# Block-diagonal keys for the cross-attention statistics, context projections at other places, paired 64-row tails in the first projection

**Trace summary.** One profiled execution on the slowest core, in us unless ns is written; L12 is line 12 of the kernel. 1 busy time (PEld: TensorE's weight loads), 2 busy tenths in 40 slices (PEclk: granted clock), 3 DMA queues, 4 the chain that ended last, 5 costly groups with the idle time before them and its releaser, 6 DMA issues. The chain is left out here.

```text
span 988.2 us, 15570 instructions; the slowest of 8 cores (980.2 to 988.2 us)
## 1 busy us (share of the span) xinstructions
PE 855.7 (87%) x5616; PEld 463.5 (47%) x5616; DVE 484.2 (49%) x978; ACT 444.5 (45%) x953; POOL 196.0 (20%) x431
## 2 busy tenths in 40 slices
PE   5999979999986899998699996899987989968986
PEld 3455433333331344444344442565655666645753
DVE  2444267888707677773644442413435322532522
ACT  0111206888857567661255555220652610282350
POOL 1000045767303001010645531001001000000100
PEclk9999956999995699997555555799999999689997
DMA  9100000000000000000700000202007050500000
GB/s 243 49 1 0 1 0 2 2 2 2 2 1 0 2 1 1 1 1 0 233 3 1 2 1 1 91 16 83 1 1 232 4 141 2 148 1 1 1 1 14
DMA packets 10138, 31.81 MB, mean 32 GB/s; under 512 B 2768, under 2 KB 6384, under 8 KB 9296
## 3 DMA queue, kind: packets, MB, share of 16 engines
q1 hardware_dynamic: 9776, 29.34, 10.0%
q10 hardware_dynamic: 288, 1.48, 0.6%
HBM read 30.48 MB, written 0.33 MB: 31 GB/s over the span
## 5 line engine op out<-in xcount | busy, mean ns | idle before, releaser
L1622 DVE TENSOR_REDUCE max_all<-units 128x4 f32<-128x1024 f32 (+1 forms) x160 | 149.3, 940 | 60.5 <-PE units L1492 59.2
L1594 ACT ACTIVATE l0s_statistics_E<-units,scalars 128x512 f32<-128x512 f32 x160 | 105.4, 688 | 23.3 <-PE units L1507 22.4
L1879 ACT ACTIVATE l0s_apply_E<-units,scalars 128x1024 f32<-128x1024 f32 x80 | 87.4, 1117 | 32.5 <-PE units L1796 32.5
L1173 PE MATMUL units<-l0s_wqkv_sb,project_turned 128*128 128x320 f32 (+1 forms) x288 | 96.1, 463 | 1.5 <-DVE project_turned L1024 1.5
L1594 ACT ACTIVATE l0c_statistics_E<-units,scalars 120x512 f32<-120x512 f32 (+1 forms) x96 | 57.2, 617 | 48.0 <-PE units L1507 46.8
L1507 PE MATMUL units<-l0s_statistics_shifted,arena 32*128 32x256 bf16 x320 | 62.1, 283 | 8.6 <-ACT l0s_statistics_E L1594 8.6
L1960 DVE TENSOR_SCALAR l0s_apply_E_int<-l0s_apply_E 128x1024 bf16<-128x1024 f32 x80 | 54.9, 687 | 29.7 <-ACT l0s_apply_E L1879 28.4
L1173 PEld LDWEIGHTS units<-l0s_wqkv_sb,project_turned 128*128 128x128 f32 (+1 forms) x288 | 46.7, 187 | 47.9 <-issue 40.3
L1197 ACT ACTIVATE arena<-units 128x960 f32<-128x960 f32 x16 | 15.5, 972 | 100.8 <-PE units L1173 100.8
L1507 PE MATMUL units<-l0c_statistics_shifted,ctx_k_turned 32*120 32x256 bf16 x160 | 52.5, 433 | 1.7 <-ACT l0c_statistics_E L1594 1.7
L1519 PE MATMUL units<-l0s_statistics_E,l0s_statistics_ones 128*32 128x256 f32 x640 | 53.8, 409 | 0.0
(11 more groups left out here) (375 smaller groups left out, 1504.5 us busy)
## 6 DMA issues: line engine op xcount, KB each, us to landing
arena<-in_l0f_w SPq DMA_DIRECT2D x1, 3840.0 KB, 16.0
weights<-in_l1f_w SPq DMA_DIRECT2D x1, 3840.0 KB, 15.9
x_sb<-in_x SPq DMA_DIRECT2D x1, 1920.0 KB, 18.7
arena<-in_l0f_w SPq DMA_DIRECT2D x1, 1600.0 KB, 19.6
weights<-in_l1f_w SPq DMA_DIRECT2D x1, 1600.0 KB, 19.7
arena<-in_l_wo SPq DMA_DIRECT2D x1, 1600.0 KB, 10.4
l0s_wqkv_sb<-in_l0s_wqkv ACTq DMA_DIRECT2D x1, 1440.0 KB, 10.0
weights<-in_l1s_wo SPq DMA_DIRECT2D x1, 800.0 KB, 7.9
```

The lines of the kernel that those rows point to most:

```text
L1173: last = nc.tensor.matmul(qkv(n)[:, part, :], norm.channels(i, k, t), w[0:ck, k, part * C:(part + 1) * C], start=k == 0, stop=k == 2)
L1594: nc.scalar.activation(E[0:key_parts, m % E_UNITS, 0:cols], exp_bank(m)[0:key_parts, 0:cols], ACT.Exp, scale=S[0:key_parts, SCORE:SCORE + ...
L1622: nc.vector.tensor_reduce(G.max_all[:, i * HALVES:(i + 1) * HALVES, 2 * p:2 * p + 2].rearrange("p t h -> p h t"), scores_of(n), AX.X, ALU. ...
L1879: nc.scalar.activation(E[0:kk, n % BUFFERS], unit(n)[0:kk, :, 0:KT * N], ACT.Exp, scale=S[0:kk, SCORE:SCORE + 1]).then_inc(exp_ready.sem, 1)
```

**Timings so far.**

| what | value |
|---|---|
| median of 3 runs | 990.13 us (988.09 to 1036.32) |
| profiled execution, its own time | 989.97 us |
| its span, slowest core | 988.2 us |
| the other cores' spans | 980.2 to 986.9 us |
| TensorE busy | 855.7 us (87%) |
| VectorE busy | 484.2 us (49%) |
| ScalarE busy | 444.5 us (45%) |
| GpSimd busy | 196.0 us (20%) |

**Task.**

```python
def fq_sym(x, bits=8):            # queries, keys, values
    qmax = 2.0 ** (bits - 1) - 1.0
    delta = jnp.maximum(jnp.max(jnp.abs(x)), 1e-08) / qmax
    return jnp.clip(jnp.round(x / delta), -qmax - 1.0, qmax) * delta

def fq_zero(x, bits=8):           # softmax weights
    levels = 2.0 ** bits - 1.0
    delta = jnp.maximum(jnp.max(x), 1e-08) / levels
    return jnp.clip(jnp.round(x / delta), 0.0, levels) * delta

def attention(x, ctx, Wq, Wk, Wv, Wo, bo, heads):      # 20 heads of 16
    q, k, v = fq_sym(x @ Wq), fq_sym(ctx @ Wk), fq_sym(ctx @ Wv)
    scores = jnp.einsum('bhnd,bhmd->bhnm', q, k) * dh ** (-0.5)
    w = fq_zero(jax.nn.softmax(scores, axis=-1))
    return jnp.einsum('bhnm,bhmd->bhnd', w, v) @ Wo + bo

h = attention(layer_norm(x), layer_norm(x), Wq1, Wk1, Wv1, Wo1, bo1, 20)   # self: 256 keys
x = x + h
h = attention(layer_norm(x), ctx, Wq2, Wk2, Wv2, Wo2, bo2, 20)             # cross: 120 keys
x = x + h
x = x + geglu_ff(layer_norm(x), Wff1, bff1, Wff2, bff2)
```

**Patch.** Three parts. In the projection the last 64 channels of the normalised rows are stored twice, in rows 0 to 63 and 64 to 127, and so are their weights; queries, keys and values of two row halves form six products, taken in three groups of two, where the two tails of a group are row-tiled at rows 0 and 64. A group has two PSUM banks, and its copy is one or two instructions.

In the cross statistics the turned keys of a tile are stored as four blocks `[128, 4, 120]`, block c holding the keys of head c in rows 32c to 32c+31 and zeros elsewhere. One product of 128 rows and 480 columns makes the scores of four heads; the shifted scores of a head take the 128-row tile against its block. A step is four heads, the lag is five steps, and VectorE copies the keys of a batch in four pieces. Twelve warm-up products are put ahead of the stage. The clearing of the query rows and the places of GpSimd's tasks change as well.

The thirteen context products inside `l0s_statistics` become two ahead of its first step, five inside, and six at the start of `l0s_apply`.

```diff
@@ -1038,7 +1038,7 @@
     G.k_turned = as_bf16(G.k_raw)
     G.ctx_k = sb("ctx_k", [128, B, C])
     G.ctx_v = sb("ctx_v", [128, B, C])
-    G.ctx_k_turned = sb("ctx_k_turned", [128, B, QT, M], BF16)
+    G.ctx_blocks = sb("ctx_blocks", [128, 4, QT, PER_TILE, M], BF16)
     G.max_all = sb("max_all", [128, B * HALVES, HEADS])
     G.sum_all = sb("sum_all", [128, B * HALVES, HEADS])
     G.ident_bf16 = sb("ident_bf16", [128, 128], BF16)
...
@@ -1164,21 +1169,24 @@
                 pe.wait_ge(weights_loaded, 32)
                 for i in range(B):
                     pe.wait_ge(*norm.turned_ready.at(i, 2))
-                    for t in range(HALVES):
-                        n = i * HALVES + t
-                        if n >= 2:
-                            pe.wait_ge(*copied.at(i - 1, t + 1))
-                        for part in range(3):
-                            for k, ck in enumerate(CKS):
-                                last = nc.tensor.matmul(qkv(n)[:, part, :], norm.channels(i, k, t),
-                                                        w[0:ck, k, part * C:(part + 1) * C],
-                                                        start=k == 0, stop=k == 2)
+                    for c, products in enumerate(PROJECTED):
+                        if i >= 1:
+                            pe.wait_ge(*copied.at(i - 1, c + 1))
+                        for s, (part, t) in enumerate(products):
+                            for k, ck in enumerate(CKS[:-1]):
+                                nc.tensor.matmul(unit(c)[:, s, :], norm.channels(i, k, t),
+                                                 w[0:ck, k, part * C:(part + 1) * C], start=k == 0, stop=False)
+                        for s, (part, t) in enumerate(products):
+                            r = s * TAIL
+                            last = nc.tensor.matmul(unit(c)[:, s, :], norm.channels(i, 2, t, r),
+                                                    w[r:r + TAIL, 2, part * C:(part + 1) * C],
+                                                    start=False, stop=True, tile_position=(r, 0))
                         last.then_inc(projected.sem, 1)
-                        if t == 0 and i + 1 < B:
+                        if c == 0 and i + 1 < B:
                             transpose(i + 1)
-                pe.wait_ge(*copied.at(B - 1, 1))
                 pe.wait_ge(G.quant_loaded, 16 * 8)
                 for c in range(EARLY_CONTEXT):
+                    pe.wait_ge(*copied.at(B - 1, c // 2 + 1))
                     project_context(nc, G, G.psum[:, c * 512:(c + 1) * 512], c // 2, c % 2).then_inc(context_ready, 1)
                 pe.wait_ge(*maxima_ready.at(0, 1))
                 shared.tensor_turn(pe, S[:, AMAX:AMAX + 3])
...
@@ -1191,11 +1199,16 @@
                     act.dma_start(G.qw[n][tuple(slice(None) for _ in G.dram[n].shape)], G.dram[n]) \
                         .then_inc(weights_loaded, 16)
                 for i in range(B):
-                    for t in range(HALVES):
-                        n = i * HALVES + t
-                        act.wait_ge(*projected.at(i, t + 1))
-                        nc.scalar.activation(stores[:, :, n * C:(n + 1) * C], qkv(n), ACT.Copy) \
-                            .then_inc(copied.sem, 1)
+                    for c, ((p0, t0), (p1, t1)) in enumerate(PROJECTED):
+                        at = (i * HALVES + t0) * C
+                        act.wait_ge(*projected.at(i, c + 1))
+                        if t0 == t1:
+                            nc.scalar.activation(stores[:, p0:p1 + 1, at:at + C], unit(c), ACT.Copy) \
+                                .then_inc(copied.sem, 1)
+                        else:
+                            nc.scalar.activation(stores[:, p0, at:at + C], unit(c)[:, 0, :], ACT.Copy)
+                            nc.scalar.activation(stores[:, p1, at + C:at + 2 * C], unit(c)[:, 1, :], ACT.Copy) \
+                                .then_inc(copied.sem, 1)
...
@@ -1238,12 +1251,11 @@
                 score_scales(nc, v, step, 0, S, shared.shared)
 
 
-SCORE_LAG = 9
-SHIFT_TILES = [(0, 1), (2, 3), (4,)]
 E_UNITS = 8
-
-
-EARLY_CONTEXT = 3
+WARM_CROSS = 12
+
+
+EARLY_CONTEXT, START_CONTEXT, LATE_CONTEXT = 3, 2, 6
 
 
 def project_context(nc, G, bank, i, part):
@@ -1263,12 +1275,20 @@
     keys = N if own_kv else M
     key_parts = 128 if own_kv else M
     KT = keys // key_parts
-    STEPS = B * PAIRS
+    AT_ONCE = 2 if own_kv else PER_TILE
+    SPAN = HEADS // AT_ONCE
+    STEPS = B * SPAN
     with P:
         S = G.scalars
 
-        scores_of = lambda n: G.psum[:, n % 2 * 1024:(n % 2 + 1) * 1024] \
-            .rearrange("p (a t k) -> p a t k", a=2, t=HALVES)[:, :, :, 0:keys]
+        def scores_of(n):
+            at = G.psum[:, n % 2 * 1024:(n % 2 + 1) * 1024]
+            if own_kv:
+                return at.rearrange("p (a t k) -> p a t k", a=2, t=HALVES)
+            return at.rearrange("p (t n) -> p t n", t=HALVES)[:, :, 0:PER_TILE * keys] \
+                .rearrange("p t (a k) -> p a t k", k=keys)
+
+        blocks = lambda i: G.ctx_blocks[:, 1 + (i - 1) % 3 if i else 0]
         exp_bank = lambda m: G.psum[:, 2048 + m % 2 * 512:2048 + (m % 2 + 1) * 512]
         GROUP = B // 2
...
@@ -1293,25 +1313,30 @@
         if own_kv:
             units = [[(h, k) for k in range(KT)] for h in range(HEADS)]
             unit_step = [h // 2 for h in range(HEADS)]
+            TOGETHER, LAG = 4, 9
+            products = lambda g: [[(u, half) for u in range(4 * g, 4 * g + 4)] for half in range(2)]
+            shift_tiles, shift_places, turn_places = [(0, 1), (2, 3), (4,)], [6, 10, 12], [5, 7, 8, 9]
         else:
-            units = [[(4 * j + r, 0), (4 * j + 4 + r, 0)] for j in (0, 2) for r in range(PER_TILE)]
-            units += [[(4 * (QT - 1) + r, 0)] for r in range(PER_TILE)]
-            unit_step = list(range(8)) + [8, 8, 9, 9]
-        U, QUADS = len(units), len(units) // 4
-        units_at, emitted = {}, []
+            units = [[(h, 0), (h + 1, 0)] for h in range(0, HEADS, 2)]
+            unit_step = [u // 2 for u in range(len(units))]
+            TOGETHER, LAG = 2, 5
+            products = lambda g: [[(u, a) for u in (2 * g, 2 * g + 1) for a in range(2)]]
+            shift_tiles, shift_places, turn_places = [(0, 1, 2), (3, 4)], [4, 6], [2, 3, 5]
+        U, GROUPS = len(units), len(units) // TOGETHER
+        units_at = {}
         for i in range(B):
             for u in range(U):
-                units_at.setdefault(i * PAIRS + SCORE_LAG + unit_step[u], []).append((i, u))
...
@@ -1321,14 +1346,12 @@
         turns = {}
         for i in range(B):
             if i >= 1:
-                places = [5, 7, 8, 9] if own_kv else [5, 8, 9]
-                for p, chunk in zip(places, first_chunks):
-                    turns.setdefault((i - 1) * PAIRS + p, []).append((i,) + chunk)
-            for p, js in zip((6, 10, 12), SHIFT_TILES):
-                turns.setdefault(i * PAIRS + p, []).append((i, "shifted", js))
+                for p, chunk in zip(turn_places, first_chunks):
+                    turns.setdefault((i - 1) * SPAN + p, []).append((i,) + chunk)
+            for p, js in zip(shift_places, shift_tiles):
+                turns.setdefault(i * SPAN + p, []).append((i, "shifted", js))
         if own_kv:
-            free = [0, 1, 2, 3] + list(range(81, 90))
-            for n, c in zip(free, range(EARLY_CONTEXT, 2 * B)):
+            for n, c in zip((1, 3, 83, 85, 87), range(EARLY_CONTEXT + START_CONTEXT, 2 * B - LATE_CONTEXT)):
                 turns.setdefault(n, []).append((c // 2, "ctx", (c % 2,)))
         number, turn_of = {}, 0
         for n in sorted(turns):
...
+                        split_maxima(i, 1)
+                        if i + 2 < B:
+                            query_integers(i + 2)
                         if i == 0:
-                            g.wait_ge(G.quant_loaded, 16 * 8)
-                        x = raw_rows(G.x, i).rearrange("p (n c) -> p n c", c=C)
-                        nc.gpsimd.tensor_tensor(x, x, bo[:, :].rearrange("p (o c) -> p o c", o=1)
-                                                .broadcast_to([128, HALVES, C]), ALU.add)
-                    split_maxima(i, 1)
-                    split_maxima(i, 2)
-                    if i + 2 < B:
-                        scale_integers(i + 2)
+                            add_bias(0)
 
             @block.tensor
...
@@ -1464,28 +1500,33 @@
                         elif kind == "q":
                             pe.wait_ge(q_int_ready, i + 1)
                         else:
-                            pe.wait_ge(shifts_ready, i * len(SHIFT_TILES) + SHIFT_TILES.index(js) + 1)
+                            pe.wait_ge(shifts_ready, i * len(shift_tiles) + shift_tiles.index(js) + 1)
                         last = turn(turn_bank, i, kind, js)
                     last.then_inc(turn_filled, 1)
 
                 def k_of(i, j, r, k0, k1):
-                    if own_kv:
```

(116 more changed lines are left out.)

93 lines of the change are left out of this document (56 added, 37 removed).

**Estimate beforehand.** TensorE was taken to bound both places that change most, the projection and the cross statistics. 990 - 14 (projection) - 24 (cross statistics) - 6 (context products) - 4 (clock in the apply stages) = 942 us, range 920 to 969.

**Effect.** Faster: a run takes 5.1% less time than it did.

The changed kernel took 942.33 us in the median (936.98 to 944.23, and one run of 991.35), the kernel before 989.11 us beside it: a ratio of 0.9494, 95% interval 0.9463 to 0.9525. Now and then an execution is some per cent longer, with a lower granted clock on some of its cores; the medians here count them, the ratios and their intervals leave them out. The profiled execution took 944.23 us, with a span of 942.4 us on its slowest core.

What follows compares the result with a forecast made beforehand.

Steps and rivals of the forecast that it cites:

- the 48 forecast: Whole kernel: the four savings of 14, 24, 6 and 4 us that take 990 us to 942.
- 24 us from this stage: Cross statistics: full 128-row products and twelve warm-ups bring the clock up, about 123 us to about 99, 24 saved.
- The pace once the clock was there: Cross statistics with the clock up: some 11.5 us a batch with hand-offs, plus 7 us of ends.
- The durations: Cross statistics: 40 VectorE maxima of about 1.15 us, 24 more small key copies, 80 ScalarE instructions of 0.686 us.
- The limit: Cross statistics with the clock up: the others limit, VectorE with about 70 us of work and ScalarE with 67.
- The products of the last 64 channels: Projection: 48 64-row tails of 144 products run in pairs, 24 x 0.53 to 0.67 us, about 14 us saved.
- a mean of 0.667 us for every product: Projection: each of 144 products takes 0.667 us, the basis for the upper saving per pair, given as 0.67.
- 0.53 us: Projection: lower end of the saving for each of 24 pairs of 64-row tails.
- 6 us from the end of the self statistics: Context products at 270 to 290 us, TensorE busy and VectorE idle: moving six to 290 to 310 saves 6 us.
- 4 us from a higher clock at the start of the applications: Start of the apply stages: the higher clock from the moved context products saves perhaps 4 us more.
- six products leave the first stretch: 6 us: Context products: six of about 1.1 us leave 270 to 290 us and fill 290 to 310, 6 us saved.

**Why the prediction was right, and where it was not.**

The time was forecast at 942 us, and the changed kernel took 942.33; the kernel before took 989.11. The direction and the main cause were right: the cross statistics, whose products with the keys now have 128 rows and not 32 (128*128 and 128*120 in the traces), run at a clock of 1.00 and no longer at 0.50, and took 106.2 us instead of 136.4. That the number came out to the microsecond is luck: the gain of the median core was 56.5 us against the 48 forecast, and the slowest core, which is what the metric takes, gave 10 of them back.

**The main cause: the cross statistics at the full clock.** The forecast took 24 us from this stage, because products on 128 rows were expected to bring the clock from 0.50 to 1.00. The stage, from the last maximum before it to its last sum, went from 136.4 to 106.2 us on the median core, and the granted clock of its steps from 0.50 to 1.00. With only this stage put back the kernel took 970.16 us and the stage 136.4 again, so it is 28 us of the gain. Three more runs show what brings the clock and what it is worth. The twelve warm-up products added to the kernel before did nothing for it (994.75 us, the clock back at 0.50 before the first exponential). The changed kernel without them was no slower (935.18 us, the clock at 1.00 within 10 us of the first exponential). And the changed kernel with its cross statistics as before and two useless 128-row products added to each step showed both clocks in one execution: a batch took 19.70 us where the clock stayed at 0.50 and 12.39 us where it had risen, against 15.55 for the old shape without them and 11.01 for the new one. At least 3.2 of the 4.5 us per batch are thus the clock; how the other 1.4 divide between the added products and the smaller number of steps was not measured. TensorE's busy time alone does not tell the two clocks apart: the old cross statistics, 95% busy on 32-row products, stayed at 0.50 to their end on every core, while the new ones run at 1.00 with 82%. Fuller products, and not more busy time, are the likeliest reading, since on six of eight cores the clock rose when 128-row products were added to the old shape. But it rose late, the added products also brought TensorE to 10.00 of 10 us busy, and the self statistics use 32-row products too and reach 1.00 (all eight cores of the kernel before from 185 us on), so what exactly about the new shape counts stays open.

**The pace once the clock was there** was forecast at 11.5 us a batch, and was 11.01. The durations were right: 1.156 us for each of the 40 maxima, 0.684 for each of the 80 exponentials, 0.466 for each of the small key copies. The limit was not. VectorE with some 70 us of work in the stage and ScalarE with 67 were to set the pace. That TensorE would not, once the clock was up, was the author's estimate, and no run shows it: TensorE was busy 77.8 us, VectorE 67.0 and ScalarE 60.7. Over four batches (44 us) they were busy 36.8, 33.6 and 30.3 us: TensorE is still the busiest and no engine is full. Hand-offs between them take the rest, as where the scores wait 1.2 us in each batch for ScalarE's copy of the shifted queries. Eight batches at 11.01 instead of 15.55 us save 36.3 us. Some of it went back at the start: from the last maximum of the stage before to the first exponential the median core needs 22.6 us and needed 16.9. The warm-ups are part of that. They took 4.79 us, most of it at 0.50, and the first turning of keys stood behind them; without them the way was 19.7 us and the stage 104.2 us. So the stage gave 30.2 us and not 24, the saving in the batches being larger than forecast and the start a cost that was not in it.

**The projection was mis-sized.** The products of the last 64 channels, now run in pairs, were to save 14 us, reckoned from a mean of 0.667 us for every product and, as the lower end, 0.53 us, an estimate of the author's that no row has. That mean mixed two shapes: the 48 products on 64 rows took 38.5 us, 0.80 us each, and fell to 19.4 us in pairs, which saves 19.1. The projection as a whole, from first to last product, went from 100.2 to 83.0 us, and with the old products put back it took 100.3 and the kernel 954.16.

**A cost was missed inside it.** The change lets GpSimd clear the key blocks, 8.10 us, behind its own part of the last norm, while VectorE still has its part to do. VectorE's instruction there began 0.09 us after the clearing, ended with it and took 8.18 us instead of 0.44. TensorE waited 2.97 us for it, and its clock fell to 0.50 once, on every core. With the clearing moved to the start of the program the projection took 78.1 us on every core, 4.9 less in the median, and the kernel 935.02 us. So the clearing held VectorE's instruction; by what means, no run shows.

**The context products paid at the other end.** The forecast took 6 us from the end of the self statistics, where TensorE was busy and VectorE idle, and 4 us from a higher clock at the start of the applications. With the products put back inside the self statistics the kernel took 947.74 us, 5 us more; the median core lost 6, and the ratios to the kernel before, 0.9591 against 0.9494, say 10. So the move is worth 5 to 10 us, and where they come from was forecast wrongly. 6.5 us, which the forecast did not have, lie ahead of the first exponential, where four context products of 2.49 us at 0.50 had stood between the first four steps. The six products now in the gap after the stage cost 1.8 us there. The self application was 2.0 us shorter in the median (158.4 against 160.4), which is all that was seen of the 4 us. The end of the self statistics gave nothing on the median core (142.3 us against 142.8 with the products put back). The step that failed is "six products leave the first stretch: 6 us": they took 1.34 us each there and not 1.1, and they were also what kept the clock up. In the three kernels that have them there (the kernel before, that kernel with the warm-ups added, and the changed kernel with the products put back) all 24 cores stayed at 1.00 to the last sum. In the changed kernel five of eight cores fell to 0.50 before it, core 5 for its last 21 us.

**Why the slowest core ate 10 us.** The self statistics took 142.6 to 145.2 us over the cores before and 137.5 to 154.0 after. The best cores gained 5 us there, near the 6 forecast; core 5 lost 11, because its clock came up at about 167 us of the span instead of about 142 on core 0 and fell early at the end. The same code, its first exponential 1 us apart on the two, had a stretch of 20.5 us at 0.50 at its start on core 0 and of 47.8 us on core 5. Before, all eight cores had 41 to 48 us there. The spread came with the move of the context products: in the three kernels that keep all thirteen inside the stage its 24 cores took 142.5 to 145.2 us, in the six that have them moved, 48 cores, 137.5 to 154.1 us and again 142.3 in the median. So the cross stage and the projection were better than forecast by 6 and 3 us, the contexts worse by 4 to 5 on the median core, some 4 us came in small parts elsewhere, and the sum met a spread over the cores that was not in it. That is how the total came out at the forecast.

**What to carry to other kernels.**

Read the granted clock of a stage beside its busy share: a stage with TensorE 95% busy at 0.50 can still have much to give, and here a shape that won the other level was worth more than the instructions it saved (at least 3.2 of 4.5 us a batch). Work that seems to be only in the way can be what holds the clock (with six context products moved, five of eight cores fell to 0.50 before the last sum): try what its move does to the clock before counting its time as saved. Warm-up products ahead of a stage gained nothing here, neither where the stage did not keep the clock nor where it found it by itself, and there they cost 2 us, since its first real product stood behind them. Where the metric is the slowest of eight cores, look at the spread over the cores of each stage. And look for what VectorE does beside a long GpSimd instruction (8.10 us here), and whether anyone waits for it; moving one such instruction gave 4.9 us.

**What the runs showed that was not expected.**

- A GpSimd memset of 9600 bf16 elements (8.10 us) held one VectorE tensor_scalar of 0.44 us for 8.18 us.
- Added work made a step shorter: 20 more products of 256 columns in a batch, and 12.39 us at 1.00 instead of 15.55 at 0.50 without them. But the clock rose only some 70 us after the first exponential on five cores, later on one and on two not at all, with TensorE 10.00 of 10 us busy before it rose.
- Cores with the same program, at the same place of it to within 1 us, were granted the full clock 25 us apart, and this, with an early fall at the end, spread one stage from 137.5 to 154.0 us.
- Warm-up products brought the full clock, for a few microseconds ahead of the old cross statistics and for 10 us on core 0 ahead of the new ones, and both times it was lost again before the first exponential.
